# The softmax maximum of the transposed scores added by a picking matmul, and the plain scores issued first

**Profiler page.** The page is one execution under the profiler, slowest core; times in us unless marked ns, Lnnn a source line. Parts: engine busy times, 40 slices in busy tenths (PEclk is TensorE's granted clock), DMA queues, the critical chain, the costliest instruction groups (busy, mean ns, idle before and its releaser), DMA issues. The chain is left out here.

```text
span 1356.3 us, 26097 instructions
## 1 busy us (share of the span) xinstructions
PE 981.2 (72%) x8734; PEld 602.2 (44%) x8734; DVE 726.3 (54%) x1733; ACT 597.9 (44%) x1036; POOL 482.1 (36%) x1012
## 2 busy tenths in 40 slices
PE   2456765765766577556766766847999998999996
PEld 1122322322332233223222322325887887888886
DVE  3434654654555456445655554847747447447443
ACT  2134544653554455444544554737226225325321
POOL 4212443443345335433543452443206006005104
PEclk9997877887777777777777787968999999999998
DMA  5654343244234323433343243002001001101001
GB/s 138 77 81 66 47 54 57 46 53 60 39 47 55 56 39 52 53 53 39 50 54 54 47 58 44 30 28 63 2 9 60 28 10 53 36 1 52 28 1 47
DMA packets 102868, 63.34 MB, mean 47 GB/s; under 512 B 7936, under 2 KB 100736, under 8 KB 102784
## 3 DMA queue, kind: packets, MB, share of 16 engines
q1 hardware_dynamic: 96256, 55.94, 25.8%
q10 hardware_dynamic: 6528, 6.29, 2.3%
HBM read 23.66 MB, written 12.58 MB: 27 GB/s over the span
## 5 line engine op out<-in xcount | busy, mean ns | idle before, releaser
L665 DVE TENSOR_REDUCE nm<-ps_s 128x4 f32<-128x1024 f32 x256 | 312.8, 1222 | 380.6 <-PE ps_s L784 379.3
L518 ACT ACTIVATE probs<-ps_st 128x1024 f32<-128x1024 f32 x256 | 259.8, 1024 | 280.0 <-PE ps_st L771 279.9
L771 PE MATMUL ps_st<-qks 51*128 51x256 bf16 x1024 | 117.2, 314 | 255.7 <-DMA qks<-nmT 255.7
L799 PE MATMUL ps_av<-probs,vst 128*32 128x256 f32 x2048 | 191.7, 451 | 7.2 <-ACT probs L518 5.2
L771 PEld LDWEIGHTS ps_st<-qks 51*128 51x128 bf16 x1024 | 30.7, 98 | 326.5 <-DMA qks<-nmT 215.5
L1157 ACT ACTIVATE silu<-ps_g 128x512 f32<-128x512 f32 x128 | 76.7, 599 | 186.9 <-PE ps_g L1344 186.8
L1269 DVE TENSOR_TENSOR hid<-silu,ps_u 128x512 f32<-128x512 f32 x128 | 87.7, 687 | 131.4 <-PE ps_u L1344 128.2
L784 PE MATMUL ps_s<-qks 48*128 48x256 bf16 x1024 | 119.1, 317 | 35.3 <-DVE nm L665 17.7
L412 POOL TENSOR_SCALAR veps<-mv 128x2 f32<-128x2 f32 x128 | 28.4, 222 | 289.3 <-DVE mv L644 176.1
L1356 PE MATMUL ps_d<-wd_sb,hid 128*64 128x128 f32 x2048 | 115.3, 273 | 2.2 <-DVE hid L1269 2.2
L1356 PEld LDWEIGHTS ps_d<-wd_sb,hid 128*64 128x64 f32 x2048 | 111.5, 137 | 7.5 <-issue 5.7
(11 more groups left out here) (170 smaller groups left out, 1724.4 us busy)
## 6 DMA issues: line engine op xcount, KB each, us to landing
qks<-qk_part SPq DMA_DIRECT2D x384, 64.0 KB
x_in<-x SPq DMA_DIRECT2D x32, 128.0 KB, 5.4
x_res<-x SPq DMA_DIRECT2D x32, 128.0 KB, 4.9
x_scratch<-x SPq DMA_DIRECT2D x32, 128.0 KB, 7.0
xn_scratch<-xn SPq DMA_DIRECT2D x32, 128.0 KB, 1.7
xn_rows<-xn_scratch SPq DMA_DIRECT2D x32, 128.0 KB, 2.1
x_rows<-x_scratch SPq DMA_DIRECT2D x32, 128.0 KB, 2.2
out<-res SPq DMA_DIRECT2D x32, 128.0 KB, 1.9
```

Of the source, the lines that this page charges most:

```text
L518: nc.scalar.activation(probs[:, u % 4], ps_st[u % 2][:], ACT.Exp, scale=SCALE).then_inc(exp_done, 1)
L665: dve.tensor_reduce(out=heads2[:, :, pair:pair + 2], in_=ps_s[:], axis=AX.X, op=ALU.max, negate=True).then_inc(max_done, 1)
L771: last = nc.tensor.matmul(ps_st[u % 2][:, g], ks[rows, c, i, kt * P:(kt + 1) * P], qs[rows, c, i, :], start=True, stop=True)
L799: last = nc.tensor.matmul(ps_av[32 * g:32 * g + 32, f], vst[:, c, kt, HH * f + i], probs[:, u % 4, g], start=(s2 == 0 and kt == 0), stop=( ...
```

**Starting point.**

| | before |
|---|---|
| median of 3 runs | 1355.9 us |
| the profiled execution | 1358.48 us, span 1356.3 us |
| mean granted TensorE clock | 0.848 |
| TensorE busy | 981.2 us (72%) |
| TensorE weight load busy | 602.2 us (44%) |
| VectorE busy | 726.3 us (54%) |
| ScalarE busy | 597.9 us (44%) |
| GpSimd busy | 482.1 us (36%) |
| DMA queue of SyncE | 96256 packets, 55.94 MB, 25.8% of 16 engines |

**Task.**

```python
q = (h @ Wq + bq).reshape(b, s, H, DH)      # b, s, H, DH = 32, 256, 16, 8
k = (h @ Wk + bk).reshape(b, s, H, DH)
v = (h @ Wv + bv).reshape(b, s, H, DH)
scores = jnp.einsum('bshd,bthd->bhst', q, k) / np.sqrt(DH)
attn = jax.nn.softmax(scores, axis=-1)
out = jnp.einsum('bhst,bthd->bshd', attn, v).reshape(b, s, d)
out = out @ Wo + bo
```

**Change tried.** The three parts of the maximum no longer go to `qks` by a transfer. They are laid out so that a transpose puts them on rows 0 to 23 (first half of the heads) and 64 to 87 (second half) of `misc`; ScalarE, between slots 5 and 6, copies all 128 rows to `nmT`, which now has two buffers. In each slot four matmuls with 48 rows write the transposed scores and four with 64 rows add to them the product of `picker` and `nmT`: `picker[:, i]` has ones in all 128 columns on the rows of head `i`'s three parts, and zeros on the others. VectorE builds `picker` once at the start. In each slot TensorE issues the plain scores first and the transposed scores second.

```diff
             qk_part = sa("qk_part", [P, 6, S], BF16)
             qk_rest = sa("qk_rest", [P, 2, S])
             nm = sa("nm", [P, 2, ST, H])
-            nm_part = sa("nm_part", [P, ST, 2, 3, HH], BF16)
+            nm_part = sa("nm_part", [P, ST, 2, HALF], BF16)
             nm_rest = sa("nm_rest", [P, ST, H])
-            nmT = sa("nmT", [3 * H, S], BF16)
+            nmT = sa("nmT", [P, 2, S], BF16)
+            pick_sum = sa("pick_sum", [P, HH])
+            picker = sa("picker", [P, HH, P], BF16)
             o_aug = sa("o_aug", [P, 2, S])
             o_rec = sa("o_rec", [P, ST * H])
             o_norm = sa("o_norm", [P, ST, D])
...
                             if has_prior(b, cc, 4):
                                 sp.wait_ge(st_done, nth(b, cc, 8, -24))
                                 settled(sp)
-                            else:
-                                sp.wait_ge(ones_done, 2 * NB4)
 
                             newest = -1
                             for n, (qpart, kpart) in enumerate(zip(QPART, KPART)):
...
                             sp.wait_ge(x1_done, nth(b, cc, 1, 1))
                             settled(sp)
                             sp.dma_start(scratch(x1_dram, b, cc), x1[:, cc % 2]).then_inc(x1_stored[cc % 2], 16)
-                        b, cc = batch(q, c, 1)
-                        if live(b, cc):
-                            sp.wait_ge(misc_free, add(misc_use(q, c, "nmT"), 1))
-                            for f in range(2):
-                                sp.dma_start(qs[HALF * f + MROW:HALF * f + MROW + 3, cc], nmT[3 * HH * f:3 * HH * (f + 1)]
-                                             ).then_inc(nm_spread[cc], 16)
 
                     steps(sp, run)
                     for n in range(2):
...
                         pool.affine_select(out=m[:], in_=m[:], compare_op=ALU.not_equal, fill=1.0, base=0,
                                            pattern=[[-1, P]], channel_multiplier=1).then_inc(consts, 1)
                     pool.memset(vst[:], 0.0).then_inc(v_done, 1)
+                    pool.memset(nm_part[:], 0.0).then_inc(consts, 1)
                     pool.iota(iota[:], pattern=[[1, S]], base=0, channel_multiplier=0,
                               allow_small_or_imprecise_dtypes=True).then_inc(consts, 1)
                     pool.wait_ge(small_loaded, 16 * NSMALL)
...
 
                             v = nm[:, cm % 2].rearrange("p t (f i) -> p t f i", f=2)
                             rest = nm_rest[:].rearrange("p t (f i) -> p t f i", f=2)
+                            parts = [nm_part[:, :, :, a * HH:(a + 1) * HH] for a in range(3)]
                             pool.wait_ge(max_done, nth(bm, cm, 8, 8))
                             if has_prior(bm, cm, 1):
-                                pbm, pcm = batch(bm, cm, -1)
-                                pool.wait_ge(nm_spread[pcm], add(32 * pbm, 32))
+                                pool.wait_ge(misc_full, add(misc_use(*batch(q, c, -1), "nmT"), 1))
                             settled(pool)
-                            pool.tensor_copy(nm_part[:, :, :, 0], v).then_inc(nm0_done, 1)
+                            pool.tensor_copy(parts[0], v).then_inc(nm0_done, 1)
                             pool.wait_ge(nm0_done, nth(bm, cm, 1, 1))
-                            pool.tensor_tensor(out=rest, in0=v, in1=nm_part[:, :, :, 0], op=ALU.subtract).then_inc(nmr_done, 1)
+                            pool.tensor_tensor(out=rest, in0=v, in1=parts[0], op=ALU.subtract).then_inc(nmr_done, 1)
                             pool.wait_ge(nmr_done, nth(bm, cm, 1, 1))
                             settled(pool)
-                            pool.tensor_copy(nm_part[:, :, :, 1], rest).then_inc(nm1_done, 1)
+                            pool.tensor_copy(parts[1], rest).then_inc(nm1_done, 1)
                             pool.wait_ge(nm1_done, nth(bm, cm, 1, 1))
-                            pool.tensor_tensor(out=nm_part[:, :, :, 2], in0=rest, in1=nm_part[:, :, :, 1],
-                                               op=ALU.subtract).then_inc(nm2_done, 1)
+                            pool.tensor_tensor(out=parts[2], in0=rest, in1=parts[1], op=ALU.subtract).then_inc(nm2_done, 1)
                         if live(b2, c2):
 
                             pool.wait_ge(norm_done[2], nth(b2, c2, 2, 2))
...
                                 act.wait_ge(h_done, nth(b4, c4, 1, 0))
                             norm_apply(0, b4, c4, xn1, x_in[:, c4 % 2])
                         slot(q, c, 5)
+                        if live(bm, cm):
+                            act.wait_ge(misc_full, add(misc_use(q, c, "nmT"), 1))
+                            nc.scalar.copy(nmT[:, cm % 2], misc[:, 0:S // 2].bitcast(BF16)).then_inc(misc_free, 1)
                         slot(q, c, 6)
                         if live(br, cr):
                             act.wait_ge(misc_full, add(misc_use(q, c, "xnT"), 1))
...
                 @block.vector
                 def _(dve):
 
-                    for n in range(NB4):
-                        for f in range(2):
-                            dve.memset(ks_f32[HALF * f + ONES:HALF * f + KROWS, n], PAIR).then_inc(ones_done, 1)
+                    dve.wait_ge(consts, 7)
+                    lines = ident[:].rearrange("p (f n) -> p f n", f=2)[:, :, 0:3 * HH]
+                    dve.tensor_reduce(out=pick_sum[:], in_=lines.rearrange("p f (a i) -> p i f a", i=HH), axis=AX.XY, op=ALU.add
+                                      ).then_inc(picker_done, 1)
+                    dve.wait_ge(picker_done, 1)
+                    dve.tensor_copy(picker[:], pick_sum[:].rearrange("p (i a) -> p i a", a=1).broadcast_to([P, HH, P])
+                                    ).then_inc(picker_done, 1)
                     dve.wait_ge(v_done, 1)
                     vs = vst[:].rearrange("p b t (g s) c -> p (b t g) s c", s=2)
                     dve.memset(vs[:, :, 0, DH:DH + 1], 1.0).then_inc(v_done, 1)
...
                             if k == 10 and live(b1, c1):
                                 dve.wait_ge(misc_free, add(misc_use(q, c, "Wo"), 1))
                                 norm_stats(1, b1, c1, y)
-                            if k == 11 and live(bm, cm):
-                                dve.wait_ge(misc_full, add(misc_use(q, c, "nmT"), 1))
-                                if has_prior(bm, cm, 1):
-                                    pb, pc = batch(bm, cm, -1)
-                                    dve.wait_ge(nm_spread[pc], add(32 * pb, 32))
-                                dve.tensor_copy(nmT[:], misc[0:3 * H, 0:S // 2].bitcast(BF16)).then_inc(misc_free, 1)
                             if k == 12 and live(b1, c1):
                                 norm_aggr(1, b1, c1)
                             if k == 13 and live(b2, c2):
...
                     def row_slot(q, c, u):
 
                         b, cc = batch(q, c, 1 if u < 4 else 2)
-                        if live(q, c):
-                            s2, kt, hs = heads(u)
-                            if u == 0:
-                                pe.wait_ge(nm_spread[c], add(32 * q, 32))
-                            if u >= 2 or has_prior(q, c, 1):
-                                pe.wait_ge(exp_done, nth(q, c, 8, u - 1))
-                            for g in (0, 2, 1, 3):
-                                f, i = hs[g]
-                                rows = slice(HALF * f, HALF * f + KROWS)
-                                last = nc.tensor.matmul(ps_st[u % 2][:, g], ks[rows, c, i, kt * P:(kt + 1) * P],
-                                                        qs[rows, c, i, :], start=True, stop=True)
-                            last.then_inc(st_done, 1)
                         if live(b, cc):
                             uu = (u + 4) % 8
                             t, pair = uu // 4, uu % 4 * 2
...
                                     last = nc.tensor.matmul(ps_s[:, f, n], qs[rows, cc, pair + n, t * P:(t + 1) * P],
                                                             ks[rows, cc, pair + n, :], start=True, stop=True)
                             last.then_inc(s_done, 1)
+                        if live(q, c):
+                            s2, kt, hs = heads(u)
+                            if u == 0:
+                                pe.wait_ge(misc_free, add(misc_use(*batch(q, c, -1), "nmT"), 1))
+                            if u >= 2 or has_prior(q, c, 1):
+                                pe.wait_ge(exp_done, nth(q, c, 8, u - 1))
+                            for n in range(2):
+                                for g in (n, 2 + n):
+                                    f, i = hs[g]
+                                    rows = slice(HALF * f, HALF * f + MROW)
+                                    nc.tensor.matmul(ps_st[u % 2][:, g], ks[rows, c, i, kt * P:(kt + 1) * P],
+                                                     qs[rows, c, i, :], start=True, stop=False)
+                                for g in (n, 2 + n):
```

(23 more changed lines are left out.)

**Outcome.** Change in run time: -17.8%.

The changed kernel takes 1112.87 us (median of 4 runs, 1110.7 to 1116.29) against 1355.81 us before (4 runs, 1352.41 to 1356.2): a ratio of 0.8215, with a 95% interval of 0.8188 to 0.8242. The forecast was 1110 us, 1055 to 1165.

The account below looks back on a forecast made before the run. It took the loop through the spreads (8.2 us issuing, 6.5 landing, 3 ahead: 17.7 us) as bound, above TensorE's 16.1; at 17.6 us per step, 32 x 7.7 = 246 us saved gives 1110 us, range 1055 to 1165.

Parts of the forecast that it names:

- the transfer's place behind twelve spreads and a store: Attention step start: TensorE waits for the maximum's transfer, last issued of the step; removing it saves about 8.0 us per step.
- The next limit: ScalarE's first cast of a batch waits until the previous batch's spreads landed: a loop of 17.7 us, taken as 17.6.
- the 6.5 us estimated: Landing of the spreads after 8.2 us of issuing, before ScalarE's next cast: 6.5 us of the loop.
- the 246 us forecast: Attention stage: 32 steps each 7.7 us shorter, saving 246 us; feed-forward stage, about 450 us, untouched.
- The sum: TensorE alone per attention step: 25.3 - 8.0 - 3 + 1.8 = 16.1 us.
- 3 us per step for the end of the low clock: First three slots of a step: with TensorE busy the clock stays high; about 3 us of the slow 9 come back.
- 1.8 us for the picks: TensorE, 32 added picking matmuls per step: 8 x 0.23 = 1.8 us at the high clock.
- The start: Attention stage before the change: 32 batch steps of about 25.3 us, from which the terms are subtracted.
- The other side: Spreads' wait replaces the maximum's, clock stays low, picks add 0.4 us per slot: steps 1.4 us longer, 1400 us; slower: chance 0.03.

**Why the prediction was right, and where two of its terms went.**

**The main cause.** The kernel got faster because TensorE no longer stops at the start of each of 32 attention steps for a transfer that lands behind the spreads of Q and K. That wait was 255.7 us over the run and is 0.0 in the changed kernel, which takes 1112.9 us instead of 1355.8. The other half of the change is not the cause: with the transfer kept and only the order in the slot turned round, the kernel took 1338.9 us (1% faster), and with the picking matmuls but the old order it took 1113.8 us. With the transfer kept and only issued sooner, from ScalarE's queue, 136.1 us of the wait went and 129.0 us of the time (one run). That ScalarE in place of VectorE now copies the transposed maximum, into two buffers instead of one, was not tried by itself.

**Why the wait was so long.** I had put it down to the transfer's place behind twelve spreads and a store. That is about half of it. On ScalarE's queue the transfer is issued 4.6 us sooner in the step, ahead of the last spreads; the wait fell to 119.6 us and the time to 1225.1 us. The other half is the landing: the waiting matmul followed the issue by 7.2 us in the median on either queue, and by 3.0 us in the last steps, which have no spreads. That the spreads' traffic makes the difference is likely but not shown, since in the kernel with only the order turned round two of these transfers, issued 0.7 and 0.8 us behind twelve spreads, let their matmul start after 3.1 us.

**The next limit, as forecast.** The prediction said that ScalarE's first cast of a batch, which waits until the spreads of the batch before have landed, would hold a step at 17.7 us, and took 17.6. The changed kernel has 17.8 us per step on average. The proof is the kernel with a second buffer for the cast's output: ScalarE's wait for the spreads, 57.6 us in the changed kernel (14.1 us before the change), is gone, a step takes 16.0 us and the kernel 1050.8. The mechanism was right; that it fits within 0.2 us is partly luck. In the middle of the run the loop takes 18.45 us, mainly because the landing takes 7.1 us there and not the 6.5 us estimated, and the shorter first and last steps bring the average down. In the same way the 246 us forecast match the 246.6 us between the spans, of which 7.6 us lie outside the steps.

**The clock and the picks, as TensorE's time.** The sum took back 3 us per step for the end of the low clock and charged 1.8 us for the picks, which gave 16.1 us. Means over the 23 steps from ScalarE's 6th cast of Q and K to its 29th:

| kernel | step, us | TensorE busy, us | granted clock |
|---|---|---|---|
| before | 26.57 | 17.29 | 0.76 |
| changed | 18.45 | 16.73 | 0.92 |
| changed, picks left out | 18.57 | 15.93 | 0.87 |
| changed, two buffers for the cast's output | 16.11 | 15.58 | 1.00 |
| the same, picks left out | 15.94 | 14.28 | 0.98 |

As work of TensorE the clock's term was right. In one step before, slots 0 to 2 took 9.00 us at a clock of 0.54, in one of the changed kernel 6.08 us at 1.00 with the picks in them. Over the 23 steps, from the kernel before to the one with two buffers and no picks, its busy time falls by 3.0 us. The picks add 1.3 us to it, fewer than the 1.8 charged. With the wait of 8.7 us taken off, the kernel before has 26.57 - 8.7 = 17.9 us; minus 3.0 plus 1.3 is 16.2 us, and 16.1 were measured once the loop through the spreads was out of the way. The changed kernel itself does not get there: the loop holds it at 18.45 us, and its clock does not stay up, as in a step in which TensorE idled 1.49 us for ScalarE and its clock then fell to 0.54 for 3.7 us.

**The same two terms, as time of the kernel.** Neither is worth as much as that. Without the low clock and without picks the step is 15.94 us, so 3.0 us less work bought about 1.9 us. Leaving the picks out saved 0.2 us per step (1043.6 instead of 1050.8 us with two buffers), and in the changed kernel nothing (1113.9 us). The rest of the work left out turned into idle time of TensorE, 0.5 us per step with the picks and 1.7 without. VectorE is the reason in the five later slots, where it is busy 9.2 of 9.9 us and its reductions follow one another without a gap; in the first three slots, where TensorE was busy all the time, leaving the picks out shortened them by 0.42 us in one step against one. So what failed is the charge of 1.8 us on the path: the sum treats TensorE as if it alone set the step, although the same text noted that VectorE was full in those five slots. The clock without picks was a little lower (0.98 against 1.00), so at an equal clock the picks may cost somewhat more.

**Why the total still fits.** Minus 3 plus 1.8 is -1.2 us per step, and on the path the two are worth about -1.9 plus 0.2, which is -1.7. Both sizes come too large for the same reason, with opposite signs. The start was too low as well: 25.3 us is an average that holds the short first and last steps. These errors partly cancel, which is luck. The forecast rested in the end on the loop of 17.6 us and not on the 16.1 us of this sum.

**The other side.** The forecast's way to a slower kernel was that the wait for the spreads would take the full place of the old one, with the clock low after it. It exists, but in a fraction of the size: 57.6 us of ScalarE's time in place of 255.7 us of TensorE's. The cast needs the spreads only in slot 2 of the next step, where the maximum was needed in slot 0. Its price of 1.4 us per step does not follow from the 0.4 us per slot that it names: three slots at the low clock give 1.2 us and eight give 3.2.

**What to carry to other kernels.**

When a wait at a transfer goes away, find the next reader or writer that depends on the same traffic and work out the period of its loop (producer, issue, landing, producer again). Here that gave 17.7 us for an average of 17.8 (18.45 in the middle of the run), where summing one engine's work gave 16.1. For a small transfer behind large ones, ask how much of the wait is its place in the program order and how much its landing: here another queue got back only the first, about half. An engine's work saved or added is not time of the step where another engine is full: 1.3 us more of TensorE's work cost 0.2 us.

**What was not expected of the hardware.**

In the changed kernel, whose TensorE is about 90% busy through most of the attention stage, an idle time of 1.49 us was followed, 1.71 us later, by 3.7 us at a clock of 0.54. Not every such hole has that effect: behind one of 1.68 us, ahead of the product with V at 588.22 us in the same trace, the clock stayed at 1.00 for the next 9 us. And less work on TensorE went with a lower clock: without the picks, at the same total time, the mean granted clock over 105 to 565 us was 0.87 against 0.93, and the products with V took 435 ns on average instead of 411. Whether the smaller load or the longer holes ahead of those products (56.3 us in all instead of 41.8) brought the clock down was not separated.
